# Graph attention and graph convolution over 32 graphs: the turned weights' exchange moved from a round trip through memory to direct on-chip transfers

**Profile.** How to read it: one execution, slowest core, us unless ns; L and a number is a source line. 1 busy time by engine, 2 the same in 40 slices (tenths; PEclk the granted TensorE clock), 3 DMA queues, 4 the chain that set the end, 5 groups by cost and what they waited for, 6 DMA issues and landing times.

```text
span 3511.9 us, 58072 instructions
## 1 busy us (share of the span) xinstructions
PE 3062.2 (87%) x16400; PEld 2625.4 (75%) x16400; DVE 2521.7 (72%) x5202; ACT 2242.2 (64%) x4113; POOL 1957.4 (56%) x1223
## 2 busy tenths in 40 slices
PE   6788899888988888988889998888998888998986
PEld 4677777777777777777777877777777777777775
DVE  6667777777777777777777777777777777776763
ACT  5566666666666666666666666666666666666662
POOL 1456555566555565555665555665555655555653
PEclk8899999999999999999999999999999999999998
DMA  5566666666666666666666666666666666666662
GB/s 180 186 192 210 211 207 210 199 206 210 215 205 192 201 213 207 218 208 196 204 210 214 210 205 197 206 211 215 208 208 201 211 209 209 213 201 192 210 196 100
DMA packets 423859, 710.95 MB, mean 202 GB/s; under 512 B 27792, under 2 KB 289936, under 8 KB 423824
## 3 DMA queue, kind: packets, MB, share of 16 engines
q1 hardware_dynamic: 423824, 710.52, 63.5%
HBM read 341.32 MB, written 301.99 MB: 183 GB/s over the span
## 4 chain that ended last, share of the span: by engine, by line
issue 46%; POOL 38%; DVE 7%; DMA 5%; PE 2%; ACT 1%; POOLq 1%; SPq 0%; DVEq 0%; ACTq 0%
POOL PTLO L891 22%; POOL H L885 4%; POOL acc L865 4%; DMA exchange<-blocks 3%; POOL acc L873 3%; POOL rstd L852 2%; DVE stats L723 2%; DVE KS L665 1%; POOL res L880 1%; PE group_bank L353 1%; DVE score_bank L688 1%; DVE blocks L698 1%; DMA PTLO<-exchange 1%; DVE osum L706 1%; POOL mv L853 0%
## 5 line engine op out<-in xcount | busy, mean ns | idle before, releaser
L891 POOL TENSOR_TENSOR PTLO<-PTLO,PTHI 128x1024 fp32r<-128x1024 f32 x512 | 1224.8, 2392 | 1304.0 <-ACT PTHI L543 1304.0
L536 ACT ACTIVATE score_bank<-score_bank,nmin 128x512 f32<-128x512 f32 x1024 | 676.0, 660 | 661.6 <-DVE nmin L688 651.0
L688 DVE CUSTOM_DVE_ANT_0 score_bank<-score_bank,mask 128x512 f32<-128x512 f32 x1024 | 708.1, 692 | 332.9 <-PE score_bank L409 324.5
L409 PE MATMUL score_bank<-KS,QS 128*128 128x512 f32 x2048 | 696.3, 422 | 198.9 <-DVE blocks L698 106.2
L698 DVE STREAM_TRANSPOSE blocks<-score_bank 128x512 f32<-128x512 f32 x1024 | 728.0, 711 | 9.4 <-ACT score_bank L536 8.7
L543 ACT CAST PTHI<-PTLO 128x1024 fp32r<-128x1024 f32 x512 | 536.2, 1047 | 221.0 <-DMA PTLO<-exchange 194.1
L433 PE MATMUL o_bank<-PTHI,VS 128*128 128x256 f32 x2048 | 560.1, 294 | 113.0 <-POOL PTLO L891 113.0
L433 PE MATMUL o_bank<-PTLO,VS 128*128 128x256 f32 x2048 | 546.4, 288 | 0.0
L433 PEld LDWEIGHTS o_bank<-PTHI,VS 128*128 128x128 f32 x2048 | 402.5, 197 | 156.3 <-POOL PTLO L891 115.5
L409 PEld LDWEIGHTS score_bank<-KS,QS 128*128 128x128 f32 x2048 | 326.5, 197 | 230.0 <-DVE blocks L698 124.1
L353 PE MATMUL group_bank<-AT,H 128*128 128x512 f32 x1488 | 416.5, 417 | 75.2 <-DVE H L675 75.2
(11 more groups left out here) (69 smaller groups left out, 3468.0 us busy)
## 6 DMA issues: line engine op xcount, KB each, us to landing
exchange<-blocks SPq DMA_DIRECT2D x512, 512.0 KB, 4.9
PTLO<-exchange SPq DMA_DIRECT2D x512, 512.0 KB, 4.3
KS<-KS SPq DMA_DIRECT2D x256, 256.0 KB, 6.0
hn<-in_x_dram SPq DMA_DIRECT2D x128, 256.0 KB, 5.2
acc<-in_x_dram SPq DMA_DIRECT2D x128, 256.0 KB, 3.2
out_dram<-res SPq DMA_DIRECT2D x128, 256.0 KB, 5.2
blocks<-in_L_gnn_Wk_dram SPq DMA_DIRECT2D x1, 1024.0 KB, 7.8
res<-in_L_gnn_Wq_dram SPq DMA_DIRECT2D x1, 1024.0 KB, 10.4
```

The source lines that it names most:

```text
L409: mm = nc.tensor.matmul(score_bank[score_place(TB * h + i)][:], QS[:, pair % 2, h % 2, P * i:P * i + P], KS[:, pair % 2, h % 2, s], start= ...
L536: nc.scalar.activation(scores[:], scores[:], ACT.Exp, scale=-1.0, bias=nmin[:, h, i:i + 1], accum_out=sums[:, h, i:i + 1]).then_inc(exp_do ...
L688: nc.vector.tensor_tensor_reduce(scores[:], scores[:], mask[:, i], 1.0, 3.4e38, ALU.add, ALU.min, nmin[:, h, i:i + 1]).then_inc(masked, 1)
L891: nc.gpsimd.tensor_tensor(PTLO[:, k % 4], PTLO[:, k % 4].bitcast(F32), PTHI[:, k % 2].rearrange("p m q r -> p q m r").bitcast(F32), ALU.su ...
```

**Old kernel.**

| what | value |
|---|---|
| time, median of 3 | 3514.28 us (3502.65 to 3517.71) |
| time of the profiled execution | 3513.93 us |
| span of the profiled execution | 3511.9 us |
| TensorE matmul (PE) busy | 3062.2 us, 87% |
| VectorE (DVE) busy | 2521.7 us, 72% |
| ScalarE (ACT) busy | 2242.2 us, 64% |
| GpSimd (POOL) busy | 1957.4 us, 56% |
| one exponential (ScalarE, L536) | 660 ns |
| one cast to `PTHI` (ScalarE, L543) | 1047 ns |
| one remainder into `PTLO` (GpSimd, L891) | 2392 ns |
| store to `exchange`, issue to landing | 4.9 us, 512 times |
| load from `exchange`, issue to landing | 4.3 us, 512 times |
| key copies, issue to landing | 6.0 us, 256 times |
| share of 16 DMA engines, SyncE's queue | 63.5% |

**Reference program.**

```python
h = jnp.maximum(_layernorm(x, axis=-1), 0.0)
# attention
q = (h @ Wq + bq).reshape(b, n, H, HD)
k = (h @ Wk + bk).reshape(b, n, H, HD)
v = (h @ Wv + bv).reshape(b, n, H, HD)
scores = jnp.einsum('bihd,bjhd->bhij', q, k) / jnp.sqrt(jnp.float32(HD))
weights = jax.nn.softmax(scores + mask[None, None, :, :], axis=-1)
x = x + jnp.einsum('bhij,bjhd->bihd', weights, v).reshape(b, n, H * HD)
# graph convolution
h = jnp.maximum(_layernorm(x, axis=-1), 0.0)
support = jnp.einsum('bni,io->bno', h, weight)
x = x + jnp.einsum('nm,bmo->bno', norm_adj, support) + bias
```

**Patch.** The store and the load are replaced by four transfers per half head, each from 32 partitions of `blocks` straight into one quarter of `PTLO`, 128 rows of 1 KB. ScalarE issues them, in the odd quarter after the turn (n = 2k - 1). Rounding is at n = 2k + 1 and weighing at 2k + 3 and 2k + 4. The copy of a head's lower half, its sum, the turning of a pair and the addition to `acc` follow the new place of the weighing, and parts of the normalisations are re-placed. SyncE keeps the other transfers.

```diff
-X1_STATS = (7, 7, 7, 8)
-X1_APPLY = (9, 9, 10, 10)
-X1_HI = (10, 10, 11, 11)
-X1_LO = (11, 11, 12, 13)
-X_STATS = (3, 5, 9, 10)
+X1_STATS = (6, 6, 6, 7)
+X1_RSTD = 8
+X1_APPLY = (9, 9, 9, 10)
+X1_HI = (9, 10, 10, 10)
+X1_LO = (10, 10, 11, 12)
+X_STATS = (3, 5, 8, 9)
+X_RSTD = 11
 X_APPLY = (13, 14, 14, 15)
 X_LOAD = (0, 2, 4, 6)
-ACC_LOAD = (12, 12, 13, 13)
+ADD_BIAS = (6, 6, 7, 8)
+ADD_BV = (13, 17, 19, 21)
+ACC_LOAD = (11, 11, 12, 13)
...
+ROUND_LAG, WEIGH_LAG = 5, 7
+
+
+def rounded(n):
+
+    return (n - ROUND_LAG) // 2 + 2 if (n - ROUND_LAG) % 2 == 0 else None
+
+
 def weighed(n):
 
-    return (n // 2 - 2, (0, 1)) if n % 2 == 0 else ((n - 5) // 2, (2, 3))
+    since = n - WEIGH_LAG
+    return since // 2 + 2, (0, 1) if since % 2 == 0 else (2, 3)
+
+
+def head_after(n, later):
+
+    since = n - WEIGH_LAG - later
+    return since // TB if since % TB == 0 else None
+
+
+def pair_after(n, later):
+
+    h = head_after(n, later)
+    return h // 2 if h is not None and h % 2 == 1 else None
...
-            def store_blocks(b, k):
-
-                sp.wait_ge(turned, 2 * (HALVES * b + k + 1))
-                sp.dma_start(exchange[k % 4].rearrange("q (c b) e -> (q c) (b e)", b=4),
-                             blocks[:, k % 2]).then_inc(blocks_stored[k % 2], 16)
-
-            def load_blocks(b, k):
-
-                sp.wait_ge(blocks_stored[k % 2], 16 * (HALVES // 2 * b + k // 2 + 1))
-                if not isinstance(b, int) or HALVES * b + k > 3:
-                    sp.sem_inc(sp_gate, 1)
-                    sp.wait_ge(pv_done, HALVES * b + k - 3)
-                sp.dma_start(PTLO[:, k % 4].bitcast(F32).rearrange("p q m r -> p q (m r)"),
-                             exchange[k % 4].rearrange("q p e -> p q e")).then_inc(blocks_loaded[k % 4], 16)
...
-                    if n % 2 == 0 and not (last and n // 2 + 1 >= HALVES):
-                        store_blocks(b, n // 2 + 1)
-                    if n % 2 == 1 and not (last and n // 2 + 1 >= HALVES):
-                        load_blocks(b, n // 2 + 1)
...
+            def exchange(b, k):
+
+                act.wait_ge(turned, 2 * (HALVES * b + k + 1))
+                if not isinstance(b, int) or HALVES * b + k > 3:
+                    act.sem_inc(act_gate, 1)
+                    act.wait_ge(pv_done, HALVES * b + k - 3)
+                for q in range(4):
+                    act.dma_start(PTLO[:, k % 4, q].bitcast(F32).rearrange("p m r -> p (m r)"),
+                                 blocks[32 * q:32 * q + 32, k % 2].rearrange("c (b e) -> c b e", b=4)
+                                 ).then_inc(exchanged[k % 4], 16)
...
-                act.wait_ge(blocks_loaded[k % 4], 16 * (HALVES // 4 * b + k // 4 + 1))
+                act.wait_ge(exchanged[k % 4], 64 * (HALVES // 4 * b + k // 4 + 1))
...
-                        if q == 0:
-                            if h > 1:
-                                o_lower_half(b, h - 2)
-                            elif not first:
-                                o_lower_half(b - 1, HEADS - 2 + h)
-                        if q % 2 == 0 and (n > 0 or not first):
-                            pt_hi_part(b, n // 2 - 1)
+                        if n % 2 == 1 and not (last and n // 2 + 1 >= HALVES):
+                            exchange(b, n // 2 + 1)
+                        done_head = ours(b, head_after(n, 0), HEADS, first)
+                        if done_head:
+                            o_lower_half(*done_head)
+                        part_of = ours(b, rounded(n), HALVES, first)
+                        if part_of:
+                            pt_hi_part(*part_of)
...
-                    need(dve, blocks_stored[k % 2], 16 * (HALVES // 2 * b + k // 2))
+                    need(dve, exchanged[(k - 2) % 4], 64 * (HALVES // 4 * b + (k - 2) // 4 + 1))
```

More of the change, by code:

```diff
@@ L123, with ours @@
 HALVES = 2 * HEADS
+ROUND_LAG, WEIGH_LAG = 5, 7
+def rounded(n):
+    return (n - ROUND_LAG) // 2 + 2 if (n - ROUND_LAG) % 2 == 0 else None
 def weighed(n):
-    return (n // 2 - 2, (0, 1)) if n % 2 == 0 else ((n - 5) // 2, (2, 3))
+    since = n - WEIGH_LAG
[6 more added lines that the diff above has]
+    return h // 2 if h is not None and h % 2 == 1 else None
+def ours(b, k, per, first):
+    return None if k is None or (first and k < 0) else (b, k) if k >= 0 else (b - 1, k + per)
 def soon(todo, h, q):
@@ L181, in gnn_layers @@
         PTHI = sb("PTHI", [P, 2, 2 * TB, 4, 32], F32R)
-        exchange = nc.dram_tensor("exchange", [4, 4, P, 2 * P], F32)
         osum = sb("osum", [P, TB, P])
@@ L225, in gnn_layers @@
         sp_gate = sem("sp_gate")
+        act_gate = sem("act_gate")
         nmean_done = [sem(f"nmean_done{n}") for n in range(2)]
@@ L231, in gnn_layers @@
         turned, pt_hi, pt_done, pv_done = sem("turned"), sem("pt_hi"), sem("pt_done"), sem("pv_done")
-        blocks_stored = [sem(f"blocks_stored{s}") for s in range(2)]
-        blocks_loaded = [sem(f"blocks_loaded{s}") for s in range(4)]
+        exchanged = [sem(f"exchanged{s}") for s in range(4)]
         o_lower, o_done = sem("o_lower"), sem("o_done")
@@ L333, in _ @@
             double_k(0, 1)
-            store_blocks(0, 0)
-            load_blocks(0, 0)
             batch(0, first=True)
@@ L416, in weigh @@
                 h, half = k // 2, k % 2
-                if n % 2 == 0 and half == 0:
+                if blocks_of_j[0] == 0 and half == 0:
                     if h % 2 == 0:
@@ L424, in weigh @@
                         pe.wait_ge(done["V"], 4 * b + 2 * (h // 4) + 2)
-                if n % 2 == 0:
+                if blocks_of_j[0] == 0:
                     pe.wait_ge(pt_done, HALVES * b + k + 1)
@@ L435, in weigh @@
                                               start=(j == 0 and s == HI), stop=(j == TB - 1 and s == LO))
-                if n % 2:
+                if blocks_of_j[-1] == TB - 1:
                     mm.then_inc(pv_done, 1)
@@ L457, in batch @@
                             weigh(b, TB * h + q)
-                        if q == 1 and h % 2 == 1 and (h > 1 or not first):
-                            turn_out(b, (h - 3) // 2)
+                        done_pair = ours(b, pair_after(TB * h + q, 1), PAIRS, first)
+                        if done_pair:
+                            turn_out(*done_pair)
             pe.wait_ge(ident_ready, 1)
@@ L487, in _ @@
                 piece(*part, BATCH)
-            for n in range(HEADS * TB, HEADS * TB + 4):
+            for n in range(HEADS * TB, HEADS * (TB - 1) + TB + WEIGH_LAG):
                 weigh(BATCH - 1, n)
@@ L621, in _ @@
             split_hi(W1, res[:], w1_loaded)
+            exchange(0, 0)
             batch(0, first=True)
@@ L627, in _ @@
             after = straight(AFTER, AFTER_HAD)
-            pt_hi_part(BATCH - 1, HALVES - 1)
-            for h in (HEADS - 2, HEADS - 1):
-                o_lower_half(BATCH - 1, h)
+            for n in range(HEADS * TB, TB * (HEADS - 1) + WEIGH_LAG + 1):
+                done_head = head_after(n, 0)
+                if done_head is not None:
+                    o_lower_half(BATCH - 1, done_head)
+                kk = rounded(n)
+                if kk is not None and kk < HALVES:
+                    pt_hi_part(BATCH - 1, kk)
             for t in range(TB):
@@ L746, in batch @@
                             group_lo(*part, b)
[L747 to L755, removed]
+                        done_head = ours(b, head_after(n, 0), HEADS, first)
+                        if done_head:
+                            o_add(*done_head)
+                        done_pair = ours(b, pair_after(n, 2), PAIRS, first)
+                        if done_pair:
+                            invert_sums(*done_pair)
+                            normalise_out(*done_pair)
                         if not first:
@@ L835, in _ @@
                 group_lo(*part, BATCH)
-            for h in (HEADS - 2, HEADS - 1):
-                o_add(BATCH - 1, h)
+            for n in range(HEADS * TB, TB * (HEADS - 1) + WEIGH_LAG + 1):
+                done_head = head_after(n, 0)
+                if done_head is not None:
+                    o_add(BATCH - 1, done_head)
             invert_sums(BATCH - 1, PAIRS - 1)
@@ L896, in batch @@
                 for n in range(HEADS * TB):
-                    if n == 8 and not first:
+                    if n == X1_RSTD and not first:
                         rstd(1, b - 1)
-                    if n % 2 == 0 and (n > 0 or not first):
-                        pt_lo_part(b, n // 2 - 1)
-                    if not first:
[L902 to L906, removed]
+                    part_of = ours(b, rounded(n), HALVES, first)
+                    if part_of:
+                        pt_lo_part(*part_of)
+                    done_pair = ours(b, pair_after(n, 3), PAIRS, first)
+                    if done_pair:
+                        add_attention(*done_pair)
+                    if not first:
+                        for t in range(TB):
```

(15 more changed lines are left out.)

**Estimate beforehand.** The prediction took TensorE as nearest its limit, with ScalarE becoming as full at the on-chip issue prices; 144 us lost less 80 us gained made it 64 us slower, about 3575 us, given as 3570 us, between 3410 and 3690 us.

**After the run.** The kernel now needs 12.1% more time.

The changed kernel takes 3934.85 us (median of 4, 3933.18 to 3942.97); the kernel before took 3514.95 us beside it. The ratio is 1.1207, with a 95% interval of 1.1176 to 1.1237: 420 us slower.

The account below looks back on a forecast made before the run.

Parts of the forecast that it names:

- The direction: Whole kernel: slower by over 0.5% was given 0.48, within 0.5% 0.15, faster by over 0.5% 0.37.
- a gain of 80 us: TensorE in steady batches: half of 166 us in 32 batches, from shorter waits for rounded half heads and doubled keys.
- a loss of 144 us: ScalarE and TensorE in steady batches: two full engines in strict order wait on each other, 4.5 us per batch.
- The price of an issue: ScalarE's stream: 326 to 588 ns each, from SyncE's rows; 64 issues per batch take 21 to 38 us.
- What hides: ScalarE: of each four issues, an estimated 0.66 us passes under work already started, 10.6 us in all per batch.
- the forecast's upper figure: ScalarE in a 106 us stretch: 69.92 us busy, gaining 10 to 27 us from issues, stands at 80 to 97 us.
- The way to a faster kernel that the forecast named: ScalarE: issues cost at most 326 ns, masked-score waits absorb them, about 3430 us; faster by over 0.5% had 0.37.
- two waits of TensorE: Steady batch: 3.1 us for rounded half heads from GpSimd, 2.1 us for doubled keys; 5.2 us if both went.

**Why the forecast missed.**

The changed kernel is 12.1% slower, 3934.85 us for 3514.95. (A quarter is one of the 32 steps of a batch; in each, every engine works through its share in a fixed order.) The main cause is where ScalarE's issues stand in its own order: four issues of 627 ns, 2.5 us, directly ahead of the lower-half copy, the cast and the exponential that now share the same odd quarter. The number that shows it: with those same issues moved behind that quarter's other work, and nothing else altered in the program, the kernel took 3531.41 us instead of 3934.85, and ScalarE's idle time put down to issuing fell from 961.3 to 107.0 us. With the issues given to SyncE it took 3267.76 us.

- The direction held, and so did the place: the forecast named issue, cast and lower-half copy together in odd quarters. Its sum was a gain of 80 us against a loss of 144 us, 3514 + 64 = 3578 us, given as 3570. Both terms were far too small, and the sign came right because the loss was too small by more.
- The step that failed is the loss: ScalarE would become as full as TensorE, and two full engines in strict order would wait on each other for 4.5 us a batch, 144 us in all. In its place the runs show 3934.85 - 3267.76 = 667 us, 20.8 us a batch. The 4.5 us had no row behind it: the forecast took ScalarE's sum over a batch, found that it just fits, and added a little for friction. The sum doesn't decide. The same 64 issues a batch, at the same median of 627 ns, cost 184 us (3451.43) at the start of the odd quarter with copy and cast in the even ones, 264 us (3531.41) behind the other work of the quarter that has copy and cast, and 667 us directly ahead of copy and cast, all against 3267.76 us; the first of the three also has the other stages at their places of before. With copy and cast left in the even quarters and the issues moved directly ahead of them, the time rose from 3451.43 to 3804.18 us.
- How the stall spreads: VectorE waits for ScalarE's group copies before it masks the next scores, and ScalarE waits for those scores. VectorE's waits for the group copies of queries and values together were 571.6 us in the changed kernel, 330.2 with the issues behind the quarter's other work and 339.9 with the issues on SyncE; TensorE's wait for turned scores was 279.5, 109.6 and 28.2 us.
- The price of an issue was a little low: 326 to 588 ns from SyncE's transfers, against 627 ns. The Trainium skill's page "Perfetto Trace Analysis", section "DMA Instruction — HWDGE (DVE, Sync)", says that the recorded time of an issue ends when the sequencer is free for its next instruction; the timeline agrees, with a copy that starts 0.10 us after the fourth issue's end, after 2.39 us idle. The Trainium skill's "DMA: Bandwidth & Descriptors", section "Issuing engines are not separate DMA queues", calls the time to initiate a transfer usually small beside the transfer; here the measurement differs: one issue takes 0.627 us of the 2.8 us from issue to landing, over a fifth, and the four of a half head follow one another for 2.5 us.
- What hides came out about as forecast, 10.6 us a batch. All issues take about 2048 x 0.627 = 1284 us, 961.3 of which show as idle time put down to issuing; that leaves 323 us, 10.1 us a batch, of which a part may lie within idle time put down to something else. ScalarE stands at 68.53 us busy plus 15.0 + 14.7 us of issue idle, 98.2 us of a 119 us stretch, beside TensorE's 99.60; the forecast's upper figure was 97 us.
- The way to a faster kernel that the forecast named asked for issues of no more than 326 ns and for ScalarE's waits for masked scores to absorb them. An issue took 627 ns, and these waits shrank only from 651.0 to 409.4 us.
- The gain was put too low: 80 us, half of two waits of TensorE. With its issues on SyncE the change gains 247 us (3267.76 against 3514.95). Of this the places alone bring some 12 us (ratio 0.9961), the rest comes with the direct transfers, of which ScalarE's cast profits too: its wait for data fell from 194.1 us before to 8.0 us, TensorE's for keys from 81.0 us to 8.1 us.
- Two of the four issues from ScalarE cost only 117 us (3384.8), so the loss is not in proportion either. That agrees with some room in each quarter, used up by the first two; the size of that room was not measured by itself.

What stays open: whether the exponential, the copy or the cast matters most behind the issues, and how much of the 667 us is due to TensorE's lower granted clock, told of below. Between the kernel with the issues on SyncE and the changed one TensorE's busy time for the same 16400 matmuls grew by 240.7 us, from 2977.6 to 3218.3, and its idle time by the other 433 us of the span; the clock's share is within the 240.7 us and was not taken apart further.

**What to carry to other kernels.**

Cost an issue on a computing engine by its length and by what stands behind it in that engine's order, not by the engine's busy share: look for the idle time "<- issue", which the busy time doesn't contain. When stages are moved by a quarter, look at which of them now share one, engine by engine. Where an engine that computes nothing, such as SyncE here, has room, give it the issues: the same transfers took 3267.76 us from there and 3934.85 us from ScalarE.

**What was not expected of the hardware.**

- An on-chip issue of 128 rows of 1 KB held its sequencer for 604 ns on SyncE and 627 ns on ScalarE, while the store and the load of 512 KB through memory held SyncE for 326 and 371 ns. Four issues for 512 KB thus take 2.4 to 2.5 us where two took 0.7.
- TensorE's mean granted clock, a mix of its levels of 2.4 and 1.2 GHz, was lower in most kernels where TensorE idled more: it was 0.948 of the upper level before, 0.923 in the changed kernel, 0.973 with the issues on SyncE (TensorE idle 450, 715 and 282 us of the span). It is no strict order: with ScalarE issuing and all stages at their places of before it was 0.942 with 395 us idle. In the steady stretches it was 0.97 with 11.4 us idle in 106, 0.93 with 19.4 us idle in 119, and 0.98 with 6.6 us idle in 106. The same 16400 matmuls were busy 3062.2, 3218.3 and 2977.6 us in these three kernels. That agrees with a stall being paid in part twice, once as idle time and once in slower matmuls; the shares were not taken apart.
